# Query norms of a linear-attention kernel: from one-column products on TensorE to transposes squared on ScalarE

## The edit

The squares of the queries are no longer taken from channel rows and summed over channels by one-column products with a vector of ones. Two new units `tq` transpose the query tiles to token rows, and ScalarE squares these with its accumulator, eight blocks of 128 x 128. The unit `qn` keeps the one product for the weights. VectorE's two reads, `weight_scale` and `query_guard`, move ahead of `conv(it, par, 7)`. The round of banks grows by two units; `qn` and `wq` move to other banks.

```diff
@@ -311,17 +311,17 @@
 
 
 
-BODY = [("z", 1, "av"), ("pv", 0, "av"), ("pv", 1, "av"), ("z", 2, "av"), ("pv", 2, "av"), ("tv", 0, "v"),
+BODY = [("z", 1, "av"), ("pv", 0, "av"), ("tq", 0, "a"), ("pv", 1, "av"), ("tq", 1, "a"), ("z", 2, "av"), ("pv", 2, "av"), ("tv", 0, "v"),
         ("z", 3, "av"), ("tv", 1, "v"), ("pv", 3, "av"), ("qk", 0, "v"), ("tv", 2, "v"), ("qn", 0, "v"), ("qk", 1, "v"),
         ("pk", 0, "av"), ("tv", 3, "v"), ("pk", 1, "av"), ("tk", 0, "v"), ("tk", 1, "v"),
         ("pk", 2, "av"), ("kk", 0, "v"), ("kk", 1, "v"), ("pk", 3, "av"),
         ("yT", 0, "a"), ("out", 0, "v"), ("yT", 1, "a"), ("zf", 0, "av"), ("yT", 2, "a"), ("out", 1, "v"), ("yT", 3, "a"),
         ("out", 2, "v"), ("wq", 0, "a"), ("out", 3, "v")]
 NEXT = ("pk", "tk", "kk", "zf")
-OUTSIDE = {"qn": 2, "wq": 0}
+OUTSIDE = {"qn": 4, "wq": 2}
 BANK = [OUTSIDE[k] if k in OUTSIDE else sum(r not in OUTSIDE for r, _, _ in BODY[:u]) % 5 for u, (k, _, _) in enumerate(BODY)]
 PLACE = {(k, n): u for u, (k, n, _) in enumerate(BODY)}
-GROUP = {"pk": "next", "tk": "next", "kk": "pair", "zf": "next", "qk": "query"}
+GROUP = {"pk": "next", "tk": "next", "kk": "pair", "zf": "next", "qk": "query", "qn": "query"}
 UNITS = {g: [u for u in BODY if GROUP.get(u[0], "this") == g] for g in ("next", "pair", "this", "query")}
 CREDITED = ("this", "query")
 UNIT = {(k, n): i for units in UNITS.values() for i, (k, n, _) in enumerate(units)}
@@ -364,7 +364,7 @@
         cv = sb("cv", [P, 4, T])
         th = sb("th", [P, 2, T])
         kqT = sb("kqT", [P, 2, 2, KG, T])
-        sq = sb("sq", [P, KG, T])
+        ssq = sb("ssq", [P, NC, KG])
         vT = sb("vT", [P, 2, T])
         ktm = sb("ktm", [P, 2, KG, NC, P])
         V = sb("V", [P, NC, HG, P])
@@ -394,6 +394,7 @@
         yn = sb("yn", [P, HG, P])
         yT = sb("yT", [P, 2, HG, P])
         junk, junk_k = sb("junk", [P, 4, P], BF16), sb("junk_k", [P, 4, P], BF16)
+        junk_q = sb("junk_q", [P, KG * NC, P], BF16)
         wn = sb("wn", [P, UNIT_COLS])
         wT = sb("wT", [P, HC, P], BF16)
         wsum, wsn, wrs, wsc = sb("wsum", [P, 1]), sb("wsn", [P, 1]), sb("wrs", [P, 1]), sb("wsc", [P, PASSES])
@@ -558,7 +559,6 @@
         @block.tensor
         def _(pe):
             ident = cst(C_ID)
-            ones = con[:, C_ONE * P:C_ONE * P + 1]
             pe.wait_ge(sem("blank"), 4)
 
             def projection(it, n, ks, first=False):
@@ -582,13 +582,8 @@
             def sums(it):
 
                 fill(pe, it, "qn", 0)
-                at(pe, "square_q", it, KG, KG)
-                for c in range(NC):
-                    for n in range(KG):
-                        o = c * KG + n
-                        last = pe.matmul(slot("qn", 0)[:, o:o + 1], sq[:, n, c * P:(c + 1) * P], ones, start=True, stop=True)
                 at(pe, "wsum", it, 1, 1)
-                last = pe.matmul(slot("qn", 0)[:, NC * KG:NC * KG + 1], wn[:, HID:UNIT_COLS], wsum[:, 0:1],
+                last = pe.matmul(slot("qn", 0)[:, 0:1], wn[:, HID:UNIT_COLS], wsum[:, 0:1],
                                  start=True, stop=True)
                 last.then_inc(full("qn"), 1)
 
@@ -628,8 +623,8 @@
                 if kind == "tv":
                     at(pe, "silu_v", it, HG, n + 1)
                 else:
-                    at(pe, "silu_k", it, 2 * KG, n + 1)
-                src = vT[:, n % 2, :] if kind == "tv" else kqT[:, par, 0, n, :]
+                    at(pe, "silu_k", it, 2 * KG, n + 1 + KG * int(kind == "tq"))
+                src = vT[:, n % 2, :] if kind == "tv" else kqT[:, par, int(kind == "tq"), n, :]
                 for c in range(NC):
                     last = pe.transpose(slot(kind, n)[:, c * P:(c + 1) * P], src[:, c * P:(c + 1) * P], ident)
                 last.then_inc(full(kind), 1)
@@ -762,7 +757,9 @@
                 nxt, par2 = it + 1, 1 - par
                 gate_z(it, 1)
                 projection(it, 4, every)
+                to_tokens(it, par, "tq", 0)
                 projection(it, 5, every)
+                to_tokens(it, par, "tq", 1)
                 gate_z(it, 2)
                 projection(it, 6, every)
                 to_tokens(it, par, "tv", 0)
@@ -892,11 +889,14 @@
                     act.activation(junk_k[:, m % 4, :], ktm[:, par, n, c, :], ACT.Square, accum_out=ssk[:, par, c, n:n + 1])\
                         .then_inc(sem("square_k"), 1)
 
-            def squares_of_queries(it, par):
-
-                at(act, "silu_k", it, 2 * KG, 2 * KG)
-                for n in range(KG):
-                    act.activation(sq[:, n, :], kqT[:, par, 1, n, :], ACT.Square).then_inc(sem("square_q"), 1)
+            def squares_of_queries(it, n):
+
+                filled(act, it, "tq", n)
+                was_read(act, "a", it - 1, "tq", n)
+                for c in range(NC):
+                    ins = act.activation(junk_q[:, NC * n + c, :], slot("tq", n)[:, c * P:(c + 1) * P], ACT.Square,
+                                         accum_out=ssq[:, c, n:n + 1])
+                ins.then_inc(free("a", "tq"), 1)
 
             def exponential(it, par, c):
 
@@ -969,12 +969,13 @@
 
             def body(it, par, last):
                 nxt, par2 = it + 1, 1 - par
-                squares_of_queries(it, par)
                 tanh_of_z(it, 1)
                 last_tap(it, par, 4)
                 tanh_of_sum(it, 4)
+                squares_of_queries(it, 0)
                 last_tap(it, par, 5)
                 tanh_of_sum(it, 5)
+                squares_of_queries(it, 1)
                 tanh_of_z(it, 2)
                 last_tap(it, par, 6)
                 tanh_of_sum(it, 6)
@@ -1130,12 +1131,12 @@
             def weight_scale(it):
 
                 filled(dve, it, "qn", 0)
-                dve.tensor_scalar(wsn[:, 0:1], slot("qn", 0)[:, NC * KG:NC * KG + 1], 1e-5, None, ALU.max)\
-                    .then_inc(sem("wsn"), 1)
+                dve.tensor_scalar(wsn[:, 0:1], slot("qn", 0)[:, 0:1], 1e-5, None, ALU.max)\
+                    .then_inc(free("v", "qn"), 1)
 
             def rounded_weights(it):
 
-                at(dve, "wsn", it, 1, 1)
+                was_read(dve, "v", it, "qn", 0)
                 dve.reciprocal(wrs[:, 0:1], wsn[:, 0:1]).then_inc(sem("wrs"), 1)
                 dve.tensor_copy(wsc[:, bass.ds(it, 1)], wsn[:, 0:1]).then_inc(sem("wsc"), 1)
                 at(dve, "wrs", it, 1, 1)
@@ -1145,9 +1146,9 @@
 
             def query_guard(it, par):
 
-                filled(dve, it, "qn", 0)
-                dve.tensor_scalar(qeps[:, par, :, :].rearrange("p c g -> p (c g)"), slot("qn", 0)[:, 0:NC * KG],
-                                  4e-24, 4e-6 * P, ALU.max, ALU.mult).then_inc(free("v", "qn"), 1)
+                was_read(dve, "a", it, "tq", KG - 1)
+                dve.tensor_scalar(qeps[:, par, :, :].rearrange("p c g -> p (c g)"), ssq[:, :, :].rearrange("p c g -> p (c g)"),
+                                  4e-24, 4e-6 * P, ALU.max, ALU.mult).then_inc(sem("qeps"), 1)
 
             def by_block(it):
 
@@ -1269,11 +1270,11 @@
                 attention(it, "qk", 0)
                 if not last:
                     bounded(nxt, par2, 0)
+                weight_scale(it)
+                query_guard(it, par)
                 conv(it, par, 7)
                 values(it, par, 2)
                 silu(it, par, 7)
-                weight_scale(it)
-                query_guard(it, par)
                 rounded_weights(it)
                 attention(it, "qk", 1)
                 if not last:
@@ -1383,7 +1384,7 @@
             def normalised(it, par, c):
 
                 if c == 0:
-                    was_read(pool, "v", it, "qn", 0)
+                    at(pool, "qeps", it, 1, 1)
                 at(pool, "square", it, HG * NC, HG * (c + 1))
                 pool.tensor_tensor(msy[:, c, :].rearrange("p (g e) -> p g e", g=KG),
                                    ssy[:, c, :].rearrange("p (g e) -> p g e", g=KG),
```

## The computation

```python
conv = silu(sum(w[None, :, j:j + 1] * padded[:, :, j:j + T] for j in range(K)))   # K = 4 taps, per channel
q, kk, v = split(swapaxes(conv, 1, 2))
q = _l2norm(q); kk = _l2norm(kk)          # over the 128 channels of a head
def step(state, inp):
    state = state * d_t; delta = (v_t - k_t @ state) * b_t
    state = state + outer(k_t, delta); o = q_t @ state
y = o * silu(z)
y = y * rsqrt(mean(y * y, axis=-1) + 1e-06) * norm_w
out = y @ W_out.T
```

## Baseline

| what | value |
| --- | --- |
| time, median of 3 runs | 3530.77 us (3530.69 to 3538.75) |
| profiled execution: its own time, span | 3535.26 us, 3533.5 us |
| busy: PE, DVE, ACT, POOL | 95%, 65%, 49%, 47% |
| granted clock of TensorE, mean | 0.956 |
| L575 projections, x2048 | 1023.0 us busy, 632 ns each |
| L1089 one tap on VectorE, x768 | 573.4 us busy, 747 ns each |
| L862 last tap on ScalarE, x256 | 174.5 us busy, 682 ns each |
| L876 tanh on ScalarE, x256 | 160.8 us busy, 628 ns each |
| L923 squares of y with accumulator, x512 | 151.8 us busy, 297 ns each |

### One profiled run, no edit

How to read it: one execution, slowest core, us unless ns; L and a number is a source line. 1 busy time by engine, 2 the same in 40 slices (tenths; PEclk the granted TensorE clock), 3 DMA queues, 4 the chain that set the end, 5 groups by cost and what they waited for, 6 DMA issues and landing times. The chain is left out here.

```text
span 3533.5 us, 64152 instructions
## 1 busy us (share of the span) xinstructions
PE 3340.9 (95%) x20082; PEld 2021.6 (57%) x20112; DVE 2285.2 (65%) x4043; ACT 1729.9 (49%) x4472; POOL 1664.4 (47%) x3100
## 2 busy tenths in 40 slices
PE   5899999999999999999999999999999999789997
PEld 4455555555555555555555555555555566455554
DVE  4566666666666666666666666666666666389988
ACT  3444444445444444445444444444444445366664
POOL 1555555555555455555545555555555555112221
PEclk8999999999999999999999999999999999899999
DMA  5022222222112221122222222222222220320000
GB/s 194 37 66 67 66 67 66 67 76 92 50 59 66 67 62 56 57 65 85 66 67 66 67 66 67 78 90 66 67 66 67 66 66 18 107 68 9 12 9 15
DMA packets 120443, 226.37 MB, mean 64 GB/s; under 512 B 56480, under 2 KB 58656, under 8 KB 106144
## 3 DMA queue, kind: packets, MB, share of 16 engines
q1 hardware_dynamic: 120096, 222.05, 20.8%
HBM read 205.23 MB, written 16.79 MB: 63 GB/s over the span
## 5 line engine op out<-in xcount | busy, mean ns | idle before, releaser
L575 PE MATMUL A<-xt,wqkv_sb 128*128 128x512 f32 x2048 | 1023.0, 632 | 61.2 <-DVE qeps L1149 53.1
L1089 DVE SCALAR_TENSOR_TENSOR cv<-A,cw,cv 128x511 f32<-128x511 f32 (+2 forms) x768 | 573.4, 747 | 310.6 <-ACT cv L862 292.5
L575 PEld LDWEIGHTS A<-xt,wqkv_sb 128*128 128x128 f32 x2048 | 384.9, 200 | 418.8 <-issue 394.4
L620 PE MATMUL A<-wz_sb,xt 128*128 128x512 f32 x1024 | 468.1, 595 | 7.7 <-issue 7.3
L645 PE MATMUL A<-wout_sb,yT 128*128 128x512 f32 x1024 | 465.8, 592 | 0.0
L1371 POOL TENSOR_TENSOR Xs<-Xs,Xd 128x126 f32<-128x126 f32 (+22 forms) x992 | 390.4, 394 | 77.7
L1368 POOL TENSOR_TENSOR Xd<-As,Xs 128x126 f32<-128x126 f32 (+22 forms) x992 | 374.1, 377 | 76.7 <-DVE As L1155 6.3
L876 ACT ACTIVATE th<-cv 128x512 f32<-128x512 f32 x256 | 160.8, 628 | 430.8 <-DVE cv L1089 430.8
L1351 POOL TENSOR_TENSOR E<-E,br 128x512 f32<-128x512 f32 x128 | 129.0, 1039 | 508.4 <-DVE br L1119 508.4
L1344 POOL TENSOR_TENSOR E<-E,cur 128x512 f32<-128x512 f32 x128 | 131.2, 1046 | 462.5 <-DVE E L1107 462.5
L620 PEld LDWEIGHTS A<-wz_sb,xt 128*128 128x128 f32 x1024 | 189.3, 191 | 213.5 <-issue 211.8
(11 more groups left out here) (191 smaller groups left out, 6279.3 us busy)
## 6 DMA issues: line engine op xcount, KB each, us to landing
wqkv_sb<-in_wqkv SPq DMA_DIRECT2D x64, 1024.0 KB, 5.9
since<-rows_scratch SPq DMA_DIRECT2D x128, 256.0 KB, 7.6
wz_sb<-in_wz SPq DMA_DIRECT2D x32, 1024.0 KB, 7.0
wout_sb<-in_wout SPq DMA_DIRECT2D x32, 1024.0 KB, 6.9
wn<-in_wffn SPq DMA_DIRECT2D x32, 320.0 KB, 3.1
a_x<-in_x SPq DMA_DIRECT2D x4, 1024.0 KB, 5.3
b_xacc<-in_x SPq DMA_DIRECT2D x4, 1024.0 KB, 5.4
x_scratch<-b_xacc SPq DMA_DIRECT2D x4, 1024.0 KB, 8.5
```

Source lines behind the costliest of these rows:

```text
L575: last = pe.matmul(slot(kind, m)[:, :], wqkv_sb[:, k, n * P:(n + 1) * P], xt[:, k, :], start=(k == 0), stop=(k == HC - 1))
L620: last = pe.matmul(slot(z_kind(c), c)[:, :], xt[:, k, c * P:(c + 1) * P], wz_sb[:, k, :], start=(k == 0), stop=(k == HC - 1))
L1089: ins = dve.scalar_tensor_tensor(o, slot(kind, m)[:, 0:T - j], cw[:, par, n, TAPS - 1 - j:TAPS - j], o, ALU.mult, ALU.add)
```

## Expected

TensorE was taken to bound the stage; 4.1 us saved less 0.88 for transposes gave 3.2 us a pass, times 31 passes 100 us. The forecast was 3440 us, range 3405 to 3500.

## Timing with the edit

Change in run time: -0.88%.

The changed kernel took 3505.81 us (median of 6 runs, 3493.5 to 3512.77) against 3535.58 us for the kernel before (6 runs, 3530.69 to 3538.75): a ratio of 0.9912, 95% interval 0.989 to 0.9933. That is faster by 0.9%, and outside the predicted range of 3405 to 3500 us. The profiled execution took 3507.11 us, its span 3505.3 us.

The account below looks back on a forecast made before the run.

Parts of the forecast that it names:

- The old wait goes: Before the next pass's first key tile: TensorE's 1.7 us wait for `qeps` goes, as VectorE's two reads stand about 3.3 us earlier.
- The new wait: At the first key tile's transposes: the chain takes 15.8 us against 12.9 us of TensorE work, so TensorE waits some 2.9 us.
- A pass at full clock: Per pass of 92.0 us: the stretch falls from 20.0 to 15.9 us, less 0.88 for transposes, saving 3.2 us.
- about 4.9 us: What goes in a pass, together: one-column products net 0.93 us, the wait of 1.7 us, and the half clock.
- Full clock at the old place: Round the first key projection: full clock without one-column products and the wait; four products take 1.88 us instead of 3.75.
- How the old fall was read: Before the first key projection: the granted clock fell to 0.50 while TensorE stood idle.
- The clock at the new place: At the key transposes: no half clock in the sum; some of the 100 us may be given back by the clock.
- the strongest way to no gain: At the key transposes: the new wait follows small products, so the clock falls and takes back 3.2 us a pass: 3535 us.
- ScalarE's squares: First half of the pass: slack for 1.9 us of squares on ScalarE ahead of the sixth tile.

## Afterwards

### Why the prediction was wrong: the clock fell at the new wait

**The old wait goes: right.** The prediction had TensorE's wait of 1.7 us for the norms' bank, ahead of the first key tile of the next pass, go once VectorE reads the bank before the seventh tile's taps. It went. With this move alone in the kernel before, the time was 3467.83 us, a ratio of 0.9806. With the transposes and squares alone and the reads in their old place it was 3563.69 us, 1.0072. The reads are the whole gain.

**The new wait: right in place, near in size.** The chain from the first query products through taps, tanh, exponential and level copies to the next key tile was added up to 15.8 us. In a traced pass of the changed kernel it ran from 1598.7 to 1614.5, 15.8 us. TensorE waits at its end, ahead of the transposes of the key tile (`kqT`), 1.98 us in the trace against 2.9 in the sum. The term that was too small is TensorE's own work over that stretch: put at 12.9 us, measured 13.8.

**A pass at full clock: near.** The prediction saved 3.2 us a pass of 92.0 us, which makes 88.8 us; the six passes of 30 that kept the clock took 89.2 us. On the way there it gave "about 4.9 us" for products, wait and half clock together, where its own parts (0.93, 1.7 and 3.75 less 1.88) make 4.5, and it called four instructions four products, where they are two; neither enters the 3.2 us.

**Full clock at the old place: right in 27 of 30 passes.** The prediction had the half clock round the first key projection go with the one-column products and the wait. In the changed kernel this place fell to half clock only in the three passes at a change of batch, where TensorE waited up to 2.8 us for the taps' weights. Each of the two alone was enough to lose it: with the reads moved and the one-column products kept, so without the wait (three passes kept one of at most 1.1 us, for the taps' weights), the clock fell in 27 of 30 passes; with the transposes and the reads in their old place, so without such products but with a wait of 3.6 us, in all 30.

**How the old fall was read: wrong in part.** The prediction had the clock fall "while TensorE stood idle". In 26 of the 30 passes before, the half clock began ahead of the idle time, by 0.04 to 1.8 us (the ends of products are modelled in the trace, which leaves the smallest of these open). Here is one, with TensorE busy from 970.20 to 974.68 us and idle until 975.92:

```profile
970.20:972.92 2.72, 2.72 (x30) 2.72 (x25) 2.47 (x4) 0.75 (x2) 0.92 (x1) 1.00 1.05 384
972.92:974.68 1.76, 1.76 (x53) 1.40 (x51) 1.73 (x3) 1.13 (x2) 1.12 (x2) 0.50 1.02 428
```

```profile
975.92 3.75 PE L575 MATMUL A<-xt,wqkv_sb 128*128 128x512 f32 x4 [1.24 <-DVE qeps L1149]
```

The columns are length, busy time of PE, PEld, DVE, ACT and POOL, granted clock, DMA share and GB/s. So small products without any wait could lose the clock, which is what the kernel with the reads alone confirmed.

**The clock at the new place: the step that failed.** The sum put the half clock behind the new wait at nothing and said only that some of the 100 us "may be given back by the clock"; the fall at the key transposes was named as the strongest way to no gain. It was the main case. In 24 of 30 passes the clock fell, 21 of them within 1.4 us behind the 2 us wait for `kqT`. A pass with 6.8 us of half clock took 92.3 us instead of 89.2, so 3.1 us went back each time. The 30 passes took 2745.5 us, 70 us more than 30 of 89.2: 62 us of it are the 21 passes with a fall behind this wait, 8 us the three passes at a change of batch. This is the main cause of the missing gain, and it is shown: with two otherwise useless products put into the wait, the clock stayed up in 27 of 30 passes and the kernel took 3446.74 us, 59 us less and 7 us from the 3440 predicted. The price of 3.2 us a pass for a fall was sized rightly; its share of passes was left out of the forecast.

The kernel before gave half a warning. It lost the clock behind small products in every one of 30 passes, in 26 of them before TensorE was idle, and the change put a wait of 2 us right behind such products: 64x64 ones, from 1611.4 to 1612.5 us of the traced pass. It had no pass that showed what such a wait does by itself.

**What the half clock costs depends on where it falls.** With the reads alone the clock fell as often (27 of 30), yet mostly for 3.4 us and ahead of the chain's end, where TensorE would have waited anyhow: 89.4 us against 88.7. In the changed kernel it falls behind the chain's end, where nothing hides it. With the transposes added the kernel was 38 us slower than with the reads alone. In the first 30 passes of the two traces (2745.5 and 2696.9 us) the difference is 49 us: about 14 us of it stand in a pass at full clock, 89.2 us against 88.7, and about 35 us in the dearer falls.

**ScalarE's squares: no cost seen.** In a traced pass four of the eight squares stand ahead of the sixth tile's last tap on ScalarE and end 0.9 us after that tile's projection, and no wait of TensorE in the first half of the pass came of it.

**Not settled.** Whether a given wait of 2 us meets a fall. With the transposes and squares left out the same wait of 1.98 us met one in 8 of 30 passes. Lengthening the pass by 0.44 or 0.86 us left 21 and 24 passes with falls, so a longer pass doesn't thin them out; the pass without that work is 0.9 us shorter, and a shorter pass was not tried by itself.

### What to carry to other kernels

When a change removes work or a wait ahead of a chain that TensorE will then wait for, price the new wait twice: its own length, and the half clock behind it. Give the second a share of the passes in the sum, and a large one if small products stand ahead of the wait and the kernel already loses the clock at such products. Look up whether an old fall began before the idle time or after it, before you put it down to the wait. Work that sits in a wait can be free and worth keeping: products that nobody needs, put where TensorE waits 2 us, bought 59 us here. Undo the parts of a change one at a time; here one part took 1.9% off the time and the other put 1.1% back on.

### What the runs showed of the hardware

In the changed kernel the clock fell although TensorE idled for only 1.98 us in one piece, and it did so 0.9 us after TensorE had gone back to work (idle to 1614.5, half clock from 1615.4 to 1622.2); in the 21 passes where it fell there it did so 0.1 to 1.4 us after the wait. It also fell with no idle time at all, behind one-column and 32x32 products at full busy time (clock 0.74 in the mean from 1665 to 1671 us of the kernel with the reads alone, TensorE busy for all 6.00 us). A busy share of 1.0 in the profile was thus no sign that the clock would hold.

The Trainium skill, "TensorE: Matmul & The Clock Gate", section "HAM oscillation — how this bites in real kernels", describes a loop in which a wait for data in every iteration brings the half rate back every time. The changed kernel agrees in kind, with 21 of 30 passes and waits of 2 us; so does the kernel with the transposes and the old place of the reads, with 30 of 30 and waits of 3.6 us. The 30 of 30 of the kernel before are no such case, as the half clock began ahead of the wait in 26 of them.

A square of 128x128 from PSUM with its accumulator read started every 0.25 us on ScalarE, so that four of them held the engine for 1.0 us, about half of what their listed durations add up to (1.92 us). Timeline of ScalarE, kernel after:

```profile
1581.88 0.26 ACT L897 ACTIVATE junk_q<-A 128x128 bf16<-128x128 f32 x1
1582.04 0.19 ACT L897 ACTIVATION_READ_ACCUMULATOR junk_q<-A 128x1 f32 x1
1582.13 0.27 ACT L897 ACTIVATE junk_q<-A 128x128 bf16<-128x128 f32 x1
```
